# ScalarE stages a group's indices when the group four places ahead has been summed

### What is the reference?

```python
edge_index = jnp.stack([src, dst])
h = jnp.maximum(_layernorm(x, axis=-1), 0.0)
x = x + L0(h, edge_index, ...)     # agg = segment_sum(h[src], dst)
h = jnp.maximum(_layernorm(x, axis=-1), 0.0)
x = x + L1(h, src, dst, ...)       # a_in  = segment_sum(feat_in[src] * iw[:, None], dst)
                                   # a_out = segment_sum(feat_out[dst] * ow[:, None], src)
h = jnp.maximum(_layernorm(x, axis=-1), 0.0)
x = x + L2(h, src, dst, ...)       # agg = segment_sum(edge_vals[:, None] * x[edge_col], edge_row)
h = jnp.maximum(_layernorm(x, axis=-1), 0.0)
x = x + L3(h, ..., edge_index, 16) # hidden rows of both ends, summed by target
```

### Which lines change?

ScalarE no longer waits for the group that held the slot before (7 places back, or 6 in the wide pass), but for the group 4 places back, which is summed later. The first groups of a pass (7, or 6 in the wide one) are staged as before, and the rings keep their sizes.

```diff
+NEAR = 4
...
             def stage_rest(n, first=1, end=GITS):
 
                 with act.Fori(first, end) as i:
-                    freed = loads(mybir.EngineType.Activation, free_tab[PASSES[n][0]], (i - 1) * RING_G, RING_G, PAIRS)
+                    freed = loads(mybir.EngineType.Activation, free_tab[PASSES[n][0]], (i - 1) * RING_G + (RING_G - NEAR), RING_G, PAIRS)
                     for j in range(RING_G):
                         act.wait_ge(summed, freed[j] + (n * PAIRS + SP_IT))
                         stage_group(n, i * RING_G + j, j)
...
                 def stage_ring(i, count):
-                    freed = loads(mybir.EngineType.Activation, free_tab[1], (i - 1) * RING_W, count, PAIRS)
+                    freed = loads(mybir.EngineType.Activation, free_tab[1], (i - 1) * RING_W + (RING_W - NEAR), count, PAIRS)
                     for j in range(count):
                         act.wait_ge(summed, freed[j] + (2 * PAIRS + SP_IT))
                         stage_group(2, i * RING_W + j, j)
```

### What does the profiler show before the change?

The page is one execution under the profiler, slowest core; times in us unless marked ns, Lnnn a source line. Parts: engine busy times, 40 slices in busy tenths (PEclk is TensorE's granted clock), DMA queues, the critical chain, the costliest instruction groups (busy, mean ns, idle before and its releaser), DMA issues. The chain is left out here.

```text
span 3411.4 us, 52351 instructions
## 1 busy us (share of the span) xinstructions
PE 2826.2 (83%) x11580; PEld 1817.4 (53%) x11581; DVE 2144.9 (63%) x6395; ACT 1115.9 (33%) x2964; POOL 2361.5 (69%) x2449
## 2 busy tenths in 40 slices
PE   4999877676795788878999887666668999999999
PEld 2444444444454455444333335444445479999998
DVE  7999844344446565556777656444444688888884
ACT  1899700000144000000000004000003567777772
POOL 4777777777777777777777776777772166666662
PEclk6999876767896899989999998777779999999999
DMA  4000033333214334446777773333331357777774
GB/s 152 2 2 2 9 105 104 104 105 104 73 27 158 107 117 126 126 124 191 208 207 208 208 206 108 105 104 105 104 105 37 117 169 212 215 212 214 215 211 147
DMA packets 184390, 439.52 MB, mean 129 GB/s; under 512 B 53944, under 2 KB 78643, under 8 KB 184253
## 3 DMA queue, kind: packets, MB, share of 16 engines
q0 software_dynamic: 135280, 372.30, 37.8%
q1 hardware_dynamic: 48973, 65.58, 5.9%
HBM read 403.39 MB, written 34.22 MB: 128 GB/s over the span
## 5 line engine op out<-in xcount | busy, mean ns | idle before, releaser
L836 POOL DMA_INDIRECT acc<-table,stg_idx x1170 | 1120.4, 958 | 364.8 <-issue 323.9
L2137 PE MATMUL psum<-acc,oh 128*128 x2600 | 938.2, 510 | 412.7 <-SPq L644 150.3
L2137 PEld LDWEIGHTS psum<-acc,oh 128*128 128x128 f32 x2600 | 605.4, 251 | 742.4 <-issue 651.3
L1058 ACT CAST stg_idx<-rec 128x2 int32 (+1 forms) x784 | 149.3, 193 | 1767.2 <-PE psum L2137 1300.6
L1518 DVE TENSOR_TENSOR acc<-acc,psum 128x257 f32 (+1 forms) x660 | 278.8, 422 | 707.5 <-PE psum L2137 693.5
L986 POOL DMA_INDIRECT TT<-qtable,stg_row x440 | 422.1, 959 | 200.0 <-issue 164.0
L862 POOL DMA_INDIRECT H<-gtable,stg_idx x391 | 374.8, 959 | 119.2 <-issue 96.3
L2158 PE MATMUL psum<-H,oh 128*128 x880 | 406.9, 604 | 42.4 <-SPq L654 30.8
L1509 DVE TENSOR_SCALAR oh<-iota,stg_lw 128x128 f32<-128x128 f32 x1320 | 405.8, 363 | 54.4 <-issue 53.1
L2450 PEld LDWEIGHTS psum<-oh,TT 128*128 128x128 f32 x3520 | 426.3, 191 | 19.5 <-issue 0.3
L2450 PE MATMUL psum<-oh,TT 128*128 128x128 f32 x3520 | 427.7, 275 | 0.0
(11 more groups left out here) (272 smaller groups left out, 3089.9 us busy)
## 6 DMA issues: line engine op xcount, KB each, us to landing
acc<-table,stg_idx POOLq DMA_INDIRECT x1173, 2.8
TT<-loc_dram SPq DMA_DIRECT2D x22, 320.0 KB, 5.2
TT<-qtable,stg_row POOLq DMA_INDIRECT x440
Wm<-loc_dram SPq DMA_DIRECT2D x22, 320.0 KB, 4.9
H<-gtable,stg_idx POOLq DMA_INDIRECT x391, 3.7
gtable<-H SPq DMA_DIRECT2D x24, 256.0 KB, 2.1
qtable<-H SPq DMA_DIRECT2D x24, 256.0 KB, 2.2
table<-H SPq DMA_DIRECT2D x8, 640.0 KB
```

The source lines that it names most:

```text
L836: pool.indirect_dma_start(out=dst[:, c, 0:D], out_offset=None, in_=src, in_offset=bass.IndirectOffsetOnAxis(ap=stg_idx[:, c:c + 1], axis=0 ...
L2137: last = mm(sum_bank(j)[:, 0:w], oh[:, 2 * j + k, :], rows_flat[:, ds(start[j] + k * S, w)], start=(k == 0), stop=(k == 1))
```

### What were the times without the change?

| | |
|---|---|
| median of 3 runs | 3413.3 us |
| profiled execution, its own time | 3413.15 us |
| its span | 3411.4 us |
| TensorE matmul busy | 2826.2 us (83%) |
| VectorE busy | 2144.9 us (63%) |
| GpSimd busy | 2361.5 us (69%) |
| ScalarE busy | 1115.9 us (33%) |
| gathers of the narrow passes, median from issue to landing | 2.8 us |
| gathers of the wide pass, median from issue to landing | 3.7 us |

### What was predicted before the run?

The prediction took GpSimd's gathers to bound the four summing passes: waits of 5 us in the second pass, 7 us in the wide one and 1 us in the first add 13 us to 3413, giving 3426 us, range 3414 to 3444.

### Faster or slower?

Change in run time: +0.99%.

The changed kernel takes 3447.01 us (median of 4 runs, 3444.38 to 3449.41), against 3412.7 us before (4 runs): 1.0099 times as long, 95% interval 1.0087 to 1.0111, or 34 us more. Lines of the kernel after stand one further down (L837 is L836 of before, L1059 is L1058).

A forecast was written before the change was run, and what follows sets the result against it.

The forecast's parts named there:

- That the gathers pace the passes, and that the time is the sum of their waits: All four summing passes: a gather starts every 1.26 us, and waits totalling 13 us add directly to 3413 us.
- The other outcome it named: Second and wide pass: TensorE's lateness sets their ends, so the time stays at 3414 us; chance of within 0.2%: 0.27.
- That the first and the last pass are all but free: First pass: lead of 5 at 600 us, half a group short at its start, 1 us; last pass taken as like it.
- One wait of about 2 x 2.5 = 5 us: Second pass, where TensorE falls behind: lead of 1 at 1170 us, short of two groups once, 5 us.
- Half a group at its dips, about 1.2 us each; I count six: Wide pass: lead of 1.5 at 1700 us, half a group short at six dips, TensorE catching up between, 7 us.

The follow-up runs named there:

- the masked kernel: The changed kernel with a mask of 255, one register operation more, at each wait against a number from the tables: 3453.88 us, 1.0123 times the kernel before.

### Why the prediction missed the size: waits counted at a few instants

Forecast were 3426 us, 13 us more; measured 3447.0 us, 34 us more and above the end of the range, 3444 us.

**The main cause.** The gathers' own pace sets the four passes, and with four groups of lead instead of seven or six they stand still where TensorE sums the group four places back too late. (The lead is the number of groups that ScalarE has staged and GpSimd not yet gathered.) Between the first and the last gather of a pass these waits add up to 2.1, 17.3, 12.8 and 1.2 us, 33 us in the profiled execution, where there was 0.7 us before; the passes get longer by 1.5, 15.7, 13.2 and 1.5 us, and the span by 31.3 us. In kernels with one register operation more at each wait the change took 3453.9 us, against 3412.5 us before. With the lead of seven put back there for 49 groups of the second pass alone, the waits of that stretch went from 12.9 us to none and the median time fell to 3441.5 us. (In the profiled executions it fell by 5.7 us, as 7 us of waits came up elsewhere.)

**That the gathers pace the passes, and that the time is the sum of their waits: right.** Each gather is 0.95 us with 0.30 us of idle time before it, before and after. The other outcome it named, that TensorE's lateness sets the ends and the waits only empty a buffer, did not come: the passes grew by the waits. In three more kernels, with four places ahead in all passes, in all but one stretch, and in the wide pass alone, the waits were 36, 30 and 18 us more than in the kernel they were read against, and the profiled times 38, 32 and 19 us longer.

**That the first and the last pass are all but free: right, though not for the place given.** They were put at 1 us together, at the start of the first pass, and measured 1.5 us each. The first pass waited only from 689 us on, and 1.2 of its 2.1 us stand between two gathers of one group, where no staging is waited for; at 600 us the lead was still 2.5 groups.

**"One wait of about 2 x 2.5 = 5 us" in the second pass: the first failing step, a term of 5 that measured 15.7 us.** The largest wait was 5.4 us, close to what the lead of one group at 1170 us gave. But it was taken for the only one. Others of 4.1, 1.1 and 0.5 us follow within 41 us, and seven more stand elsewhere in the pass. Most were there to be read: with the stagings and gathers of the kernel before compared at every group, the pass is short at eight places, by 6.9 us at the most and 18.4 us in all. One wait also fed the next. TensorE came back from its other products with rows for four units (a unit is the part of a group that belongs to one block of 128 nodes) instead of five and idled 2.7 us for the fifth. It began the next product 3.9 us later than before, and the gathers stood again. With five places ahead there was one wait, 4.7 us, the five units were summed without a break, and the kernel took 3418.0 us, 4 us over the kernel before measured beside it. There, too, the price by the lead at that instant, 2.5 us, was low.

**"Half a group at its dips, about 1.2 us each; I count six" in the wide pass: a term of 7 that measured 13.2 us.** There were 15 waits with a mean of 0.85 us (two of them, 1.8 us together, of another kind): the size was somewhat high, the number far too low. The lead had been read at one instant; read at every group, the kernel before is short at twelve places, by 0.3 to 1.7 us and 11.2 us in all. With the change in the wide pass alone the kernel took 3429.5 us, 17 us over the kernel before (both with the added register operation), so these waits are the wide pass's own. Ten of the 15, with 9.9 us, wait for a group that is cut into two units, as 24 of the 196 groups are. With the products between the sums cut from 1.9 to 0.6 us the waits were 9.5 us against 12.9, and the time was not clearly less (3452.9 against 3453.9 us). So the cut groups carry most of these waits by the traces; no run was made without them, and why the other cut groups brought no wait stays open. At five places ahead the waits are all gone.

### What carries over to other kernels?

A ring has to be deeper than its mean use. Find the longest stretch in which the consumer takes nothing, and what it eats between two such stretches; here 4.5 groups lay between two, and five in hand were nearly enough where four were not. With too few, an interruption costs its own wait and can delay the next one: five places ahead cost 4 us, four cost 34 (41 with the register operation at each wait, which the kernel with five has too).

When a lead is read from a trace, don't take it at a few instants. Compare, for every group, when it would become ready under the change with when it is taken now, and add up the greatest shortfall of each separate place. For four places ahead this gives 32 us, where the passes grew by 31.9. That it comes so near is in part luck, as places close together don't pay each in full: for five it gives 14 us in the second pass, where one wait of 4.7 us came.

### What did the runs show of the hardware?

A gather's row lasts 0.95 us, while its rows land 2.8 us after its issue (3.7 us in the wide pass), so the round that the ring must cover is longer than the rows of GpSimd suggest. The Trainium skill says of such rows, in "Perfetto Trace Analysis", section "DMA Instruction — SWDGE (GPSIMD)", that the profiler ends the instruction when the last descriptor has been made, not when the data has moved. The trace agrees, with 0.95 us against 2.8 us.

One register operation more at each of these waits cost nothing measurable with seven and six places ahead (0.9997 times, 0.9987 to 1.0007). With four places ahead the masked kernel is at 1.0123 and the plain one at 1.0099 times the kernel before, with intervals that overlap a little: so whether it costs more there is not clear.

One idle gap of the wide pass, 1.5 us beyond the usual 0.30 us, stands between the two gathers of one group, behind a gather of 1.2 us, at the same gather in all five kernels with four places ahead in that pass, and not before. It is counted among the waits above. Both gathers need the same staging, so it isn't a wait for ScalarE, though the profile names it; what it is stays open. Smaller gaps between the two gathers of one group, of 0.7 us in the second pass before and 1.2 us in the first pass after, follow gathers of the usual 0.95 us.
